# GpSimd's wait for free gather slots: once per four chunks in place of once per two

### What is the reference?

```python
h = relu(_ln(x @ W1 + b1, g1, bt1))
row, col = (edge_index[0], edge_index[1])
h_src = h[row]
ef = concatenate([h_src, h[col]], axis=1)
edge_weights = sigmoid(relu(ef @ We1 + be1) @ We2 + be2)[:, 0]
aggr = segment_sum(edge_weights[:, None] * h_src, col, num_segments=n)
gate = sigmoid(concatenate([h, aggr], axis=-1) @ Wg + bg)
h_new = gate * aggr + (1.0 - gate) * h
```

### Which lines change?

GpSimd waits ahead of every fourth chunk. The wait then covers the slots of that chunk and the three after it. With c the chunk, the wait before was for `wsum` of pair c/2 - 5, at every even c; it is now for pair c/2 + 1 - 5 = c/2 - 4, at every c that is a multiple of four.

```diff
     V_SLOTS, G_SLOTS, Q_SLOTS, Q_BATCH = 8, 10, 16, 4
+    GATHER_RUN = 4
...
             for c in range(n_gather):
-                if c % 2 == 0:
-                    need(eng, "wsum", c // 2 - G_SLOTS // 2)
+                if c % GATHER_RUN == 0:
+                    need(eng, "wsum", (c + GATHER_RUN - 2) // 2 - G_SLOTS // 2)
                 if c == own_slots + RING_GATHERS:
```

### What does the profiler show before the change?

How to read it: one execution, slowest core, us unless ns; L and a number is a source line. 1 busy time by engine, 2 the same in 40 slices (tenths; PEclk the granted TensorE clock), 3 DMA queues, 4 the chain that set the end, 5 groups by cost and what they waited for, 6 DMA issues and landing times.

```text
span 2087.0 us, 44754 instructions
## 1 busy us (share of the span) xinstructions
PE 1614.9 (77%) x14694; PEld 1506.3 (72%) x14695; DVE 1663.6 (80%) x4900; ACT 1087.2 (52%) x2658; POOL 1405.1 (67%) x1430
## 2 busy tenths in 40 slices
PE   3999997666777678878878778887888778778780
PEld 3788786555766677878878777787788778777750
DVE  7777886877998579788788888798798687777656
ACT  1566564675553255555565555465555454445335
POOL 4465530487677777777777777777777777777735
PEclk9999999697898699999899999999899998999885
DMA  7899998037444556656665656666566666666502
GB/s 278 278 333 317 323 367 277 11 101 247 127 132 135 153 170 183 176 171 180 173 185 167 185 170 198 195 188 194 174 200 195 182 197 179 198 193 185 145 8 62
DMA packets 278514, 392.87 MB, mean 188 GB/s; under 512 B 74753, under 2 KB 178436, under 8 KB 278155
## 3 DMA queue, kind: packets, MB, share of 16 engines
q1 hardware_dynamic: 218783, 230.00, 34.5%
q0 software_dynamic: 57024, 155.79, 25.9%
q10 hardware_dynamic: 2476, 4.22, 0.6%
HBM read 374.69 MB, written 15.12 MB: 187 GB/s over the span
## 4 chain that ended last, share of the span: by engine, by line
POOL 44%; PE 26%; issue 18%; DVE 6%; DMA 3%; SPq 1%; ACT 1%; DVEq 1%; ACTq 0%; POOLq 0%
POOL x_rows L969 27%; PE psum L521 9%; POOL ring L969 9%; POOL late_gathers L969 8%; PE psum L556 3%; PE psum L573 2%; PE psum L1342 2%; PE psum L1434 2%; DMA x_rows<-src_table,lane_src 1%; PE psum L1372 1%; DVE stats L1821 1%; PE psum L529 1%; DVE ring L1833 1%; PE psum L550 1%; DVE x_rows L1833 1%
## 5 line engine op out<-in xcount | busy, mean ns | idle before, releaser
L969 POOL DMA_INDIRECT x_rows<-src_table,lane_src x720 | 691.3, 960 | 230.0 <-issue 216.3
L562 DVE SCALAR_TENSOR_TENSOR psum<-psum,we_all 128x1024 f32<-128x1024 f32 (+1 forms) x273 | 272.6, 999 | 142.6 <-PE psum L556 141.7
L1179 ACT ACTIVATE weight<-logit,be_all 128x12 f32<-128x12 f32 (+2 forms) x149 | 45.2, 304 | 619.7 <-DVE logit L564 618.0
L556 PE MATMUL psum<-x_rows,ident 128*128 128x128 f32 x1440 | 220.7, 317 | 157.1 <-DMA x_rows<-src_table,lane_src 156.8
L577 DVE TENSOR_TENSOR sums<-sums,psum 128x128 f32 (+4 forms) x812 | 201.1, 248 | 175.1 <-issue 101.0
L556 PEld LDWEIGHTS psum<-x_rows,ident 128*128 128x128 f32 x1440 | 204.9, 227 | 167.3 <-issue 145.8
L564 DVE TENSOR_REDUCE logit<-psum 128x8 f32<-128x1024 f32 (+1 forms) x273 | 267.0, 978 | 20.4 <-issue 0.4
L969 POOL DMA_INDIRECT ring<-src_table,lane_src x236 | 225.8, 957 | 71.9 <-issue 70.4
L568 DVE TENSOR_SCALAR weighted<-iota,lane_dst,weight 128x40 f32<-128x40 f32 x1188 | 271.0, 329 | 0.0
L969 POOL DMA_INDIRECT late_gathers<-src_table,lane_src x232 | 222.1, 957 | 70.7 <-issue 70.0
L521 PE MATMUL psum<-ring 128*64 128x128 f32 x3128 | 220.0, 283 | 26.1 <-issue 21.0
(11 more groups left out here) (266 smaller groups left out, 3417.2 us busy)
## 6 DMA issues: line engine op xcount, KB each, us to landing
ring<-in_edge_attr SPq DMA_DIRECT2D x195, 512.0 KB, 5.2
ring<-rel_table SPq DMA_DIRECT2D x74, 512.0 KB
ring<-cell_table SPq DMA_DIRECT2D x121, 256.0 KB
ring<-src_table SPq DMA_DIRECT2D x144, 128.0 KB
x_rows<-src_table,lane_src POOLq DMA_INDIRECT x720
ring<-dst_table SPq DMA_DIRECT2D x297, 32.0 KB
ring<-src_table SPq DMA_DIRECT2D x104, 64.0 KB
src_table<-ring SPq DMA_DIRECT2D x12, 512.0 KB, 2.9
```

What stands on the lines that cost most here:

```text
L556: last = eng.matmul(out[:, j, :], ident[:, :], rows_[:, j, 0:P], start=False, stop=True, skip_group_check=True)
L562: eng.scalar_tensor_tensor(hid, hid, 0.0, wide["we2"][:, :].unsqueeze(1).to_broadcast([P, n, P]), ALU.max, ALU.mult)
L969: eng.indirect_dma_start(gathered(c)[:, j, :], None, src_table, bass.IndirectOffsetOnAxis(ap=lane_src[:, t:t + 1], axis=0)).then_inc(gathe ...
```

### How fast was the old version?

| | |
|---|---|
| median of 3 runs | 2086.74 us (2085.74 to 2088.72) |
| profiled execution, its own time | 2088.7 us |
| its span in the profile | 2087.0 us |
| PE (TensorE) busy | 1614.9 us, 77% |
| DVE (VectorE) busy | 1663.6 us, 80% |
| ACT (ScalarE) busy | 1087.2 us, 52% |
| POOL (GpSimd) busy | 1405.1 us, 67% |
| chain that ended last | POOL 44%, PE 26%, issue 18%, DVE 6% |
| mean granted TensorE clock | 0.899 |

### Faster or slower?

Run time went up by 3.3%.

| | before | after |
|---|---|---|
| median, lowest to highest (10 runs each) | 2086.63 us (2083.52 to 2088.72) | 2161.84 us (2137.68 to 2178.84) |
| profiled execution, its own time | 2088.7 us | 2144.57 us |
| its span | 2087.0 us | 2142.9 us |
| mean granted TensorE clock | 0.899 | 0.877 |
| busy PE / DVE / POOL | 1614.9 / 1663.6 / 1405.1 us | 1645.3 / 1663.6 / 1405.0 us |

The kernel became slower, outside the predicted range: after to before is 1.0333 (95% interval 1.0299 to 1.0366). This ratio goes by the seven runs of after within 1.5% of its fastest, with a median of 2158.67 us; the other three (2173.0 to 2178.8 us) stand in the table alone. The profiled execution is one of the quicker ones of after and shows 55.9 us of the loss. In the changed kernel every line number is one higher: the gathers are L970, the hidden sum L557, the weighted sums L574.

The account below looks back on a forecast made before the run. From about 475 to 1983 us the prediction took GpSimd's issue of 1,188 gathers as the bound. It summed 2086.7 + 10 (start) + 8 (steady state) = 2104.7 us and predicted 2104 us, range 2095 to 2118 us.

Parts of the forecast that it names:

- The direction: For the whole kernel: slower by over 0.2%, with a chance of 0.92.
- The start: At pairs 4 and 5: pair 4 now waits for pair 0's sums, pair 5 follows 10.0 us later, moving the end 10 us.
- The steady state: Even pairs after the start wait for sums of pair q-4: mean loss 0.1 us over 72 even pairs, 8 us.
- one miss of about 2 us: At pair 26: the sums of pair 22 end after its old start, so it would start about 1.9 us later.
- The forecast of the other side: TensorE, not GpSimd, holds the pace; its reserve absorbs the 10 us, giving 2087 us; chance of within 0.2%: 0.05.

### Why was the prediction wrong?

**The direction and the source of the loss were right, the size and the way it builds up were not.** The main cause of the measured loss is that GpSimd now needs the weighted sums of a nearer pair, which closes a loop between GpSimd and TensorE: 51.7 us of new waits in it, and 7.5 us at the start, make up the loss of the profiled execution. The prediction said that the change removes only waits that were already met, and adds strictness: each even pair q asks for the weighted sums of pair q-4 where it had asked for those of q-5. A kernel that waits ahead of every pair, as before the change, but asks for q-4, took 2170.4 us, as slow as the changed one (2161.8 us). So the stricter request is the cause, and the rarer wait is none that shows. The order of TensorE's work shows the same from the other side: with the weighted sums moved ahead of the destination products in each step, the changed kernel took 2097.3 us, and the kernel before with the same move took 2093.1 us against 2091.3 us beside it, no gain.

**The start, forecast as 10.0 us, was right in kind and a little high.** GpSimd stands ahead of pair 4 until the sums of pair 0 are done, and from there on sets the pace. The changed kernel's trace has 7.5 us more idle time there, and a kernel with this part alone was 8.8 us slower (2095.3 us, ratio 1.0042, 1.0026 to 1.0059; 6.6 us by the medians).

**The steady state, forecast as 8 us, is the step that failed.** The prediction took the slack, 0.5 to 3 us at most pairs and one miss of about 2 us, from the kernel before, and estimated a mean loss of 0.1 us for each of 72 even pairs, which is 7.2 us and not 8. Read pair by pair, the trace of the kernel before has eight of the 66 even pairs from 18 on whose new sums ended too late for their start there, by 12 us together, so the estimate was low even taken by itself. The trace of the changed kernel has 51.7 us of stalls there, 0.7 us a pair, and its median lies 75 us above that of before, which leaves some 66 us beside the start. The slack was read as if it were a property of the stage. It is one of a loop, and the change closes that loop: last gather of pair q-2, its rows landed, its hidden sum, the weighted sums of pair q-4, first gather of pair q. In the kernel before, a late hidden sum moved nothing: the rows of pair 24 came 5.3 us after their last issue and its hidden sum took 3.75 us, but GpSimd had one more pair of slots and kept its 10.1 us a pair. In the changed kernel, a late sum holds GpSimd back, its next rows come late, and TensorE stands for them, 5.0 us on average ahead of even pairs in the stalled stretch. Two things then make the next sums later still. The rows land after 4.0 us in place of 2.3, while loads of 512 KB and 256 KB run beside them; in the stalled stretch the load of 256 KB began before the last issue of every such pair was over, in the calm one nearly always after it. And the hidden sum takes 3.6 us in place of 2.1, at TensorE's lower clock level. The way round the loop grows from 8.1 us in the calm stretch to 11.6 us, over the 10.1 us that GpSimd takes for a pair. So one late pair is followed by another, for 40 pairs in one stretch, and 56 pairs in the next run free. Pair 64, forecast 2.8 us early, stood 1.0 us beyond its usual gap.

**Which of the two keeps it going: both.** With those loads cut to slivers (what the products then read is stale) the changed kernel took 2104.7 us. With 48 added products that keep TensorE busy ahead of even pairs (they overwrite those pairs' destination part) it took 2112.6 us, with the landing unchanged. Each leaves 8 to 11 us of the 51.7 us of stalls. How much would be left with both gone wasn't tried. The first stall of the long stretch follows the late landing of pair 24, which the kernel before has too; what shifts the loads against the gathers, and so begins and ends a stretch, stays open.

**The forecast of the other side did not come.** It said that TensorE's stored pairs would absorb the start's loss, for 2087 us. A kernel with the start's part alone lost 8.8 us, so they did not.

On the clock the Trainium skill, page "TensorE: Matmul & The Clock Gate", section "HAM oscillation — how this bites in real kernels", describes this pattern: short bursts of products with a DMA wait between them, each wait cooling the clock again, so that the next burst starts cold. This case's trace agrees: 5.83 us of idle time, then 3.76 us for products that took 1.95 us one pair earlier. The Trainium skill, page "DMA: Bandwidth & Descriptors", section "Latency and other measured facts", says that access to HBM, the device memory, takes longer at high load. That fits the landing, 3.0 us over the stage with the large loads and 2.2 us without; that the memory rather than the shared DMA engines makes the difference no run here shows.

### What carries over to other kernels?

A slack read from a trace holds only while nothing feeds back through it. Before a buffer is asked for one step earlier, add up the way from the last fill to the release, at the slow clock and with a late landing that the trace shows, and compare that with the time of the filler's steps in between. Here pair 34 in the trace of the kernel before would have given it: 4.4 us landing, 3.8 us hidden sum, 2.9 us to the weighted sums and 1.9 us for them are 13.0 us, against 10.1 us. Waiting once for several slots saved nothing here, where each wait was already met, and cost depth of the buffer. If it has to be done, free the slots as early in the consumer's step as can be: that one reordering took the stalls behind the start from 51.7 us to 11.1 us, and the kernel from 2161.8 us to 2097.3 us. Look also at when other loads start: here, where the same loads began only after the last gather was issued, the rows came 2.1 us after it on average.

### What did the runs show that was not expected?

The same kernel has two ways of running within one execution, 30.0 us of stalls over pairs 26 to 65 and none over pairs 66 to 121, with a granted clock of 0.88 and 0.93 in these stretches. Its times spread over 41 us (2137.7 to 2178.8) where those of before spread over 5 us; that the spread comes from how many pairs are spent in either way is likely, but only one execution has a trace. Cutting the loads raised the granted clock in the stretch from 740 to 1190 us from 0.88 to 0.94 with not one product added, and TensorE was busy there for about as long (350.3 and 345.9 us). Its idle time lay in shorter pieces, 2.1 us on average ahead of the hidden sums of even pairs and 2.5 us ahead of odd ones, in place of 5.0 us and nothing. That this alone raised the clock isn't shown: the kernel before has 1.3 and 2.3 us there, and a clock of 0.91.
